# Two-layer graph network on one Trainium2 core: the bias of the second message layer moves from TensorE to the Vector engine, in a turn of eight groups

## The chip, the cores and the metric

One NeuronCore of a Trainium2 chip. The metric is the device time of one launch in microseconds (us), from host inputs in memory to the finished output. A group below is the unit of work of the stage in question: 128 windows (one for each partition) of four edges each.

## What is computed

The reference applies two graph layers to 12,500 nodes of 128 features, over 412,500 directed edges. The change is in the first layer's messages. Per edge:

```
edge_input = concat(x[row], x[col], edge_attr)
h    = silu(edge_input @ eW1 + eb1)
m_ij = silu(h @ eW2 + eb2)          # eb2: the bias that the change moves
agg  = segment_sum(m_ij, row)       # sums of messages by node
```

After that come the node update (two more dense layers) and a second layer that is two hops of weighted sums over the edges. None of that is touched.

## The kernel before, in words

The kernel is one program of several stages, each a block with its own semaphores: counting and sorting of the edges, a pass that writes each edge's first-layer part as a row to memory, the message stage with sums by node (the one of the change), the node update, and then twice a spread of rows and a gather with sums.

The message stage has GF = 960 groups. Group k is a gather of 128 runs of R = 4 edge rows, all of one block of 128 nodes. For it the engines do this:

- GpSimd (`gather`, line 1092) waits for the window numbers that the Vector engine copied (line 1106) and for the group four back to have left its buffer (`s_z`), then issues one indirect DMA (line 1099) into a ring of RING = 4 buffers `gat`.
- SyncE (`load`, line 1082) loads the block's node part `pt`, three bfloat16 pieces, in turns of four (line 1086).
- The Vector engine (`one_hot`, line 1124) turns the nodes' numbers of the group into offsets (line 1126), keeps the edge weights (1128), copies the next window number (1106), writes the one-hot matrices `hot` in float32, 128x512 (1133), and casts them to bfloat16, `hot_b` (1137). `add` (line 1139) adds a finished group's sums from PSUM to the block's row of `big_b`; the block's number is in a register, loaded by `numbers` (line 143) for four groups at once at the head of a turn.
- TensorE runs `transposes` (1207: four transposes of `hot_b`), `pre2` (1224: the bias, as a product of ones with a bfloat16 tile that holds the bias in three pieces, 512 columns; 1226: four float32 products with eW2, each issued as two instructions), `pre1` (1215: four transposes of gathered rows; 1218: three products with the node part) and `sums` (1234: four float32 products of one-hot with messages).
- ScalarE (line 1168) does three 128x512 passes a group: `copies` of the transposed one-hots (1173), `silu_msg` (1178, from PSUM after pre2) and `silu_hid` (1183, from PSUM after pre1).

No planner orders this: each engine's program is a loop over turns of four groups, unrolled, and the semaphores tie the engines. In TensorE's turn k the order is transposes(k+1), pre2(k-1), pre1(k), sums(k-1). ScalarE's is copies(k+1), silu_msg(k-1), silu_hid(k). The Vector engine's is numbers at the head of each fourth turn, then one_hot(k+2), add(k-1). transposes(k) waits for `hot_b` of k (`s_hot`), pre2(k) for hid of k (`s_hid`), silu_msg(k) for pre2(k) (`s_mp`), sums(k) for the message (`s_m`), add(k) for sums(k) (`s_ag`).

Ahead of the loop the Vector engine prepares the bias: memsets of its tile and of ones (1110, 1111), a chain of casts and subtractions that splits the float32 bias in three bfloat16 pieces (1116, 1118) and three copies of them into the tile (1121).

Of the kernel before, what the change touches and what calls it, by code (L numbers as in the profile page):

```python
# [5 lines left out]
P = 128  # L6
D = 128
# [6 lines left out]
CH = 4  # L14
# [41 lines left out]
def gnn(nc, n_nodes, n_edges, x, src, edges, w_node, b_node, w_edge, e_w2, e_b2, w_update, n_b2, b_hop, fc, bf, out):  # L56
# [39 lines left out]
    with ctx:  # L96
# [945 lines left out]
        with ExitStack() as st:  # L1042
# [7 lines left out]
            w_f = sb("w_f2", [P, D], stack=st)  # L1050
            w_part = sb("w_part2", [P, 3, D], bf16, stack=st)
            w2 = from_a(D)
            b2 = from_a(CH * D // 2).bitcast(bf16).rearrange("p (t f) -> p t f", f=D)
            ones = from_a(P // 2).bitcast(bf16)
# [3 lines left out]
            hot = from_a(RING * R * P).rearrange("p (r t s) -> p r t s", r=RING, t=R)  # L1058
            hot_b = from_a(R * P).bitcast(bf16).rearrange("p (u t s) -> p u t s", u=2, t=R)
            turned_sb = from_a(R * P).bitcast(bf16).rearrange("p (u e) -> p u e", u=2)  # L1060
            hid = from_a(2 * R * P).rearrange("p (u e) -> p u e", u=2)
            msg = from_a(2 * R * D).rearrange("p (u e) -> p u e", u=2)
# [3 lines left out]
            s_w, s_zero, s_wp = sem("e_weights"), sem("e_zeroed"), sem("e_weight_parts")  # L1066
# [7 lines left out]
            ZEROED = 3 + 3  # L1074
            block = st.enter_context(nc.Block())

            @block.sync
            def _(sp):
                sp.dma_start(w_f[:, :], e_b2.partition_broadcast(P)).then_inc(s_w, 16)
                sp.dma_start(w2[:, :], e_w2).then_inc(s_w, 16)  # L1080

                def load(i):
                    blocks = numbers(sp, s_row, i * RING, RING, NBR)
                    for r in range(RING):
                        wait(sp, s_z, i * RING + r - RING + 1)
                        sp.dma_start(pt[:, r, :, :].rearrange("p s f -> p (s f)"),
                                     p_v[bass.ds(blocks[r], 1), :, :].rearrange("b p f -> (b p) f")).then_inc(s_pt[r], 16)
                looped(sp, GF // RING, load)
# [14 lines left out]
            @block.vector  # L1103
            def _(v):
                def window(k, r):
                    v.tensor_copy(wix[:, r:r + 1], windows[:, bass.ds(k, 1)]).then_inc(s_wix, 1)

                for r in range(RING):
                    window(r, r)
                v.memset(b2[:, :, :], 0.0).then_inc(s_zero, 1)  # L1110
                v.memset(ones[:, :], 1.0).then_inc(s_zero, 1)
                v.memset(big_b[:, :, :], 0.0).then_inc(s_zero, 1)
                v.wait_ge(s_w, 32)
                v.wait_ge(s_zero, 3)
                for s in range(3):
                    v.tensor_copy(w_part[:, s, :], w_f[:, :]).then_inc(s_wp, 1)
                    v.wait_ge(s_wp, 2 * s + 1)
                    v.tensor_tensor(w_f[:, :], w_f[:, :], w_part[:, s, :], ALU.subtract).then_inc(s_wp, 1)
                    v.wait_ge(s_wp, 2 * s + 2)
                for s in range(3):  # L1120
                    v.tensor_copy(b2[32 * s:32 * s + 1, :, :], w_part[32 * s:32 * s + 1, s, :].unsqueeze(1).to_broadcast([1, CH, D])).then_inc(s_zero, 1)
                v.wait_ge(s_zero, ZEROED)

                def one_hot(k, i, r, last):
                    v.wait_ge(s_gat[r], i * 16 + 16)
                    v.tensor_scalar(f_rel[:, bass.ds(k, 1), :].rearrange("p a r -> p (a r)"), gat[:, r, :, D + 1], sgrp[:, bass.ds(k, 1)], None,
                                    ALU.subtract).then_inc(s_rel, 1)
                    v.tensor_copy(f_w[:, bass.ds(k, 1), :].rearrange("p a r -> p (a r)"), gat[:, r, :, D]).then_inc(s_kept, 1)
                    if not last:
                        window(k + RING, r)  # L1130
                    wait(v, s_ag, k - RING + 1)
                    v.wait_ge(s_rel, k + 1)
                    v.tensor_tensor(hot[:, r, :, :], f_rel[:, bass.ds(k, 1), :].rearrange("p a r -> p (a r)").unsqueeze(2).to_broadcast([P, R, P]),
                                    iota_n[:, :].unsqueeze(1).to_broadcast([P, R, P]), ALU.is_equal).then_inc(s_hot, 1)
                    wait(v, s_tp, k - 1)
                    v.wait_ge(s_hot, 2 * k + 1)
                    v.tensor_copy(hot_b[:, r % 2, :, :], hot[:, r, :, :]).then_inc(s_hot, 1)

                def add(k, r, block_):
                    v.wait_ge(s_ag, k + 1)  # L1140
                    into = big_b[:, bass.ds(block_, 1), :].rearrange("p a f -> p (a f)")
                    wait(v, s_add, k)
                    v.tensor_tensor(into, into, ps[:, SUMS + r % 2, 0:D], ALU.add).then_inc(s_add, 1)

                def before_last(i):
                    return isinstance(i, int) and i == GF // RING - 2

                def chunk(i):
                    first, last = isinstance(i, int) and i == 0, isinstance(i, int) and i == GF // RING - 1
                    skip = 1 if first else 0  # L1150
                    blocks = [None] * skip + numbers(v, s_row, i * RING - 1 + skip, RING - skip, NBR)
                    for r in range(RING):
                        k = i * RING + r
                        if not (last and r >= RING - 2):
                            one_hot(k + 2, i + (r + 2) // RING, (r + 2) % RING, last or (before_last(i) and r >= 2))
                        if not (first and r == 0):
                            add(k - 1, (r - 1) % RING, blocks[r])
                one_hot(0, 0, 0, False)
                one_hot(1, 0, 1, False)
                STEPS = GF // RING  # L1160
                chunk(0)
                with v.Fori(1, STEPS - 2) as i:
                    chunk(i)
                chunk(STEPS - 2)
                chunk(STEPS - 1)
                add(GF - 1, RING - 1, numbers(v, s_row, GF - 1, 1, NBR)[0])

            @block.scalar
            def _(act):
# [5 lines left out]
                def silu_msg(k, r):  # L1175
                    act.wait_ge(s_mp, k + 1)
                    wait(act, s_ag, k - 1)
                    act.activation(msg[:, r % 2, :], ps[:, PRE2 + r % 2, :], ACT.Silu).then_inc(s_m, 1)  # L1178
# [20 lines left out]
            def _(pe):  # L1199
                pe.wait_ge(s_w, 32)  # L1200
                pe.wait_ge(s_zero, ZEROED)
# [8 lines left out]
                def pre1(k, i, r):  # L1210
                    pe.wait_ge(s_cp, k + 1)
                    pe.wait_ge(s_pt[r], i * 16 + 16)
                    wait(pe, s_hid, k - 1)
                    for t in range(R):
                        pe.matmul(ps[:, PRE1 + r % 2, t * P:(t + 1) * P], gat[:, r, t, 0:D], ident[:, :], is_transpose=True,
                                  start=(t == 0), stop=False, skip_group_check=True)
                    for s in range(3):
                        last = pe.matmul(ps[:, PRE1 + r % 2, :], pt[:, r, s, :], turned_sb[:, r % 2, :], start=False, stop=(s == 2), skip_group_check=True)  # L1218
                    last.then_inc(s_z, 1)

                def pre2(k, r):
                    pe.wait_ge(s_hid, k + 1)
                    wait(pe, s_m, k - 1)
                    pe.matmul(ps[:, PRE2 + r % 2, :], ones[:, :], b2[:, :, :].rearrange("p t f -> p (t f)"), start=True, stop=False, skip_group_check=True)
                    for t in range(R):
                        last = pe.matmul(ps[:, PRE2 + r % 2, t * D:(t + 1) * D], hid[:, r % 2, t * P:(t + 1) * P], w2[:, :], start=False, stop=True,  # L1226
                                         skip_group_check=True)
                    last.then_inc(s_mp, 1)
# [8 lines left out]
                def chunk(i):  # L1237
                    last = isinstance(i, int) and i > 0
                    for r in range(RING):
                        k = i * RING + r  # L1240
                        first = isinstance(k, int) and k == 0
                        if not (last and r == RING - 1):
                            transposes(k + 1, (r + 1) % RING)
                        if not first:
                            pre2(k - 1, (r - 1) % RING)
                        pre1(k, i, r)
                        if not first:
                            sums(k - 1, (r - 1) % RING)
                transposes(0, 0)
                looped_to_last(pe, GF // RING, chunk)  # L1250
                pre2(GF - 1, RING - 1)
                sums(GF - 1, RING - 1)
# [594 lines left out]
```

## Time and profile before

| | us |
|---|---|
| median of 3 runs | 16996.11 |
| the three runs | 16941.49 to 17004.70 |
| the profiled execution, its own time | 16968.23 |
| its span, first to last instruction | 16966.5 |
| TensorE busy in the span | 10495.5 (62%) |
| Vector engine busy | 8896.9 (52%) |
| ScalarE busy | 5819.7 (34%) |
| GpSimd busy | 6741.8 (40%) |
| mean granted clock of TensorE | 0.781 of full |

Busy shares are means over stages with different limits, so they don't say what bounds the message stage; that has to be read inside it. PE is the matmul side of TensorE, PEld its weight loads, DVE the Vector engine, ACT ScalarE, POOL GpSimd. A merged row of the timeline shows the start of its first instruction and the time to the end of its last. Ends of matmuls are modelled. A row's duration is from the start of its results to their end, so the next instruction on the same engine may start before the row's end.

### The profile page before, as it was taken

To read this page: it belongs to the slowest core of one execution; us is meant where nothing else is said; L and a number is where in the kernel's file an instruction comes from. 1 tells how busy PE (TensorE), PEld (TensorE's weight loads), DVE (VectorE), ACT (ScalarE), POOL (GpSimd) and SP (SyncE) were. 2 spreads that over 40 slices of the span, in tenths; PEclk is the share of its full clock that TensorE was granted. 3 is DMA by queue.
4 is the path that set the end of the run, shared out by engine and by line. 5 is a ranking of instruction groups with operands and counts; after the bars stand their busy time and mean duration, and the time that the engine had idled before them with its cause. 6 is when DMAs were issued, how large, how long until landed. Compare 5 with 4: busy or idle time off the path is not lost. (4 is left out here: it accounts for less than half of the span.)

```text
span 16966.5 us, 338648 instructions
## 1 busy us (share of the span) xinstructions
PE 10495.5 (62%) x82777; PEld 9050.2 (53%) x83480; DVE 8896.9 (52%) x28703; ACT 5819.7 (34%) x12819; POOL 6741.8 (40%) x6544
## 2 busy tenths in 40 slices
PE   3413444444444444449999999788777778876664
PEld 2212333333333333348888888677666667765664
DVE  7995444444444444435555555455566655555556
ACT  1201222222222222225555555544455542234443
POOL 0214555555555555542222222100155640036664
PEclk9655555655655555579999999899988889988777
DMA  4321222222222222223333333288755564432223
GB/s 133 119 78 33 43 43 43 43 43 44 44 43 43 43 43 42 43 58 107 107 107 107 107 107 107 85 182 183 176 154 153 154 135 95 95 83 73 73 74 79
DMA packets 1900254, 1494.23 MB, mean 88 GB/s; under 512 B 593919, under 2 KB 1704191, under 8 KB 1900023
## 3 DMA queue, kind: packets, MB, share of 16 engines
q1 hardware_dynamic: 1530231, 769.82, 18.2%
q0 software_dynamic: 313472, 685.18, 17.6%
q10 hardware_dynamic: 56448, 37.89, 0.7%
q8 instruction: 61, 1.00, 0.0%
q14 instruction: 42, 0.34, 0.0%
HBM read 868.86 MB, written 623.37 MB: 88 GB/s over the span
## 5 line engine op out<-in xcount | busy, mean ns | idle before, releaser
L719 POOL DMA_INDIRECT rec<-edge_dr,ixr x3328 | 3310.0, 995 | 2892.3 <-DVE ixr L726 1941.5
L839 PE MATMUL ps<-big_a,turned 128*128 x9984 | 1543.2, 280 | 1882.2 <-issue 1881.7
L1631 ACT ACTIVATE late<-big_a,f_w 128x129 f32<-128x129 f32 (+1 forms) x5760 | 1647.3, 364 | 1772.1 <-remote 439.6
L839 PEld LDWEIGHTS ps<-big_a,turned 128*128 128x128 bf16 x9984 | 1029.4, 121 | 2088.4 <-issue 2051.4
L1575 POOL DMA_INDIRECT big_a<-hop_dr,j_wix x960 | 1190.1, 1240 | 1745.8 <-DVE j_wix L1582 1192.2
L1099 POOL DMA_INDIRECT big_a<-row_dr,wix x960 | 936.6, 976 | 2367.7 <-PE ps_e L1218 2329.8
L802 ACT ACTIVATE rows<-ps 128x512 f32<-128x512 f32 x832 | 499.6, 600 | 3982.2 <-DMA edge_dr<-ring 3282.9
L1575 POOL DMA_INDIRECT big_a<-hop_dr,g_wix x960 | 989.0, 1030 | 1885.7 <-DVE g_wix L1582 1225.7
L1649 PE MATMUL j_ps<-j_hot,late 128*65 128x128 f32 x7680 | 1116.1, 313 | 641.8 <-ACT late L1631 448.7
L1647 PE MATMUL g_ps<-late,g_hot 128*128 128x129 f32 x7680 | 1171.7, 322 | 495.0 <-DVE big_a L1603 232.7
L1649 PEld LDWEIGHTS j_ps<-j_hot,late 128*65 128x65 f32 x7680 | 1035.6, 163 | 722.2 <-ACT late L1631 346.0
L1647 PEld LDWEIGHTS g_ps<-late,g_hot 128*128 128x128 f32 x7680 | 1118.3, 233 | 548.4 <-issue 199.9
L780 DVE CAST big_b<-ps 128x4 f32 (+1 forms) x832 | 135.9, 163 | 2416.9 <-DMA late<-in_x 2379.7
L797 ACT ACTIVATE turned<-ps 128x1024 bf16<-128x1024 bf16 x832 | 854.2, 1027 | 1353.6 <-PE ps L824 1094.2
L837 PE MATMUL ps<-we,turned 128*128 128x128 bf16 x3328 | 914.4, 275 | 618.0 <-issue 511.2
L1234 PEld LDWEIGHTS ps_e<-big_a 128*128 128x128 f32 x7680 | 1000.5, 191 | 147.7 <-ACT big_a L1178 44.9
L822 PE MATMUL ps<-ident_b,hot_d 128*128 128x128 bf16 x3328 | 460.8, 275 | 986.9 <-issue 516.3
L1521 PE MATMUL f_ps<-big_b,f_hot 128*128 x6656 | 925.9, 282 | 186.4 <-ACT big_a L1507 74.2
L1521 PEld LDWEIGHTS f_ps<-big_b,f_hot 128*128 128x128 f32 x6656 | 837.2, 192 | 351.3 <-issue 335.8
L1226 PEld LDWEIGHTS ps_e<-big_a 128*128 128x128 f32 x7680 | 1008.7, 192 | 24.9
L1521 PE MATMUL i_ps<-big_a,i_hot 128*128 x6656 | 926.4, 282 | 152.2 <-ACT big_a L1507 73.3
L1234 PE MATMUL ps_e<-big_a 128*128 128x128 f32 x7680 | 1012.5, 275 | 0.8 <-ACT big_a L1178 0.7
(332 smaller groups left out, 22378.0 us busy)
## 6 DMA issues: line engine op xcount, KB each, us to landing
row_dr<-rows SPq DMA_DIRECT2D x832, 260.0 KB
hop_dr<-big_a SPq DMA_DIRECT2D x832, 258.0 KB, 4.6
hop_dr<-big_a SPq DMA_DIRECT2D x832, 130.0 KB, 4.8
big_a<-p_dr SPq DMA_DIRECT2D x960, 96.0 KB
ring<-in_edges SPq DMA_DIRECT2D x202, 320.0 KB, 3.5
rec<-edge_dr,ixr POOLq DMA_INDIRECT x3328
edge_dr<-ring SPq DMA_DIRECT2D x101, 320.0 KB, 3.8
big_a<-row_dr,wix POOLq DMA_INDIRECT x960
```

The costliest lines, as they stand in the source:

```text
L719: pool.indirect_dma_start(rec[:, r, t, :], None, edge_dr, bass.IndirectOffsetOnAxis(ap=ixr[:, r, t:t + 1], axis=0)).then_inc(s_rec[r], 16)
L797: act.activation(turned_sb[:, r % 2, :, :], turned_ps[r % 2], ACT.Copy).then_inc(s_cp, 1)
L837: pe.matmul(into, turned_sb[:, u, 1, t * P:(t + 1) * P], we[:, :], start=True, stop=False, skip_group_check=True)
L839: last = pe.matmul(into, turned_sb[:, u, 0, t * P:(t + 1) * P], q_tab[:, bass.ds(blocks[t], 1), s, :].rearrange("p a f -> p (a f)"), start ...
L1099: pool.indirect_dma_start(gat[:, r, :, :].rearrange("p t w -> p (t w)"), None, row_dr, bass.IndirectOffsetOnAxis(ap=wix[:, r:r + 1], axis= ...
L1226: last = pe.matmul(ps[:, PRE2 + r % 2, t * D:(t + 1) * D], hid[:, r % 2, t * P:(t + 1) * P], w2[:, :], start=False, stop=True, skip_group_ ...
L1234: last = pe.matmul(ps[:, SUMS + r % 2, 0:D], hot[:, r, t, :], msg[:, r % 2, t * D:(t + 1) * D], start=(t == 0), stop=(t == R - 1))
L1521: last = pe.matmul(ps[:, 2 + r % 2, t * P:(t + 1) * P], hot[:, r % 2, t * P:(t + 1) * P], from_[:, bass.ds(blocks[t], 1), :].rearrange("p ...
L1575: pool.indirect_dma_start(gat[:, r % AHEAD, :, :].rearrange("p t w -> p (t w)"), None, table, bass.IndirectOffsetOnAxis(ap=wix[:, r // AHE ...
L1631: act.activation(wgt[:, r % RING, t, :], gat[:, r % AHEAD, t, :], ACT.Copy, scale=f_w[:, bass.ds(k, 1), t]).then_inc(s_wgt, 1)
L1647: last = pe.matmul(ps[:, r % 8, 0:width], hot[:, r % RING, t, :], wgt[:, r % RING, t, :], start=(t == 0), stop=(t == R - 1))
L1649: last = pe.matmul(ps[0:width, r % 8, 0:P], wgt[:, r % RING, t, :], hot[:, r % RING, t, :], start=(t == 0), stop=(t == R - 1))
```

## The change

The bias `b2` becomes a float32 tile loaded by broadcast, and the Vector engine adds it: a new function `bias(k, r)` reads pre2's 128x512 result from PSUM, adds `b2` and writes a float32 tile `biased` (two buffers). silu_msg then reads `biased` in place of PSUM. The product on line 1224, the tile of ones and the preparation of the three pieces go. pre2 of group k now waits until bias of group k-2 has read the PSUM bank (`s_bias`), no longer for the message.

The turn of the Vector engine and of TensorE is eight groups (HOTS = 8, with eight one-hot buffers). The gather ring stays at four. The Vector engine's order in turn k is bias(k-1), one_hot(k+2), then at the head of the eight the register load for all eight, then add(k-3). TensorE's order is transposes(k+1), pre2(k-1), pre1(k), sums(k-2): the sums run two groups back, where they ran one back.

```diff
-            w_f = sb("w_f2", [P, D], stack=st)
-            w_part = sb("w_part2", [P, 3, D], bf16, stack=st)
+            HOTS = 2 * RING
             w2 = from_a(D)
-            b2 = from_a(CH * D // 2).bitcast(bf16).rearrange("p (t f) -> p t f", f=D)
-            ones = from_a(P // 2).bitcast(bf16)
+            b2 = from_a(D)
...
-            hot = from_a(RING * R * P).rearrange("p (r t s) -> p r t s", r=RING, t=R)
+            hot = from_a(HOTS * R * P).rearrange("p (r t s) -> p r t s", r=HOTS, t=R)
...
+            biased = from_a(2 * R * D).rearrange("p (u e) -> p u e", u=2)
...
-                for s in range(3):
-                    v.tensor_copy(w_part[:, s, :], w_f[:, :]).then_inc(s_wp, 1)
...
-                    v.tensor_tensor(w_f[:, :], w_f[:, :], w_part[:, s, :], ALU.subtract).then_inc(s_wp, 1)
...
+                def bias(k, r):
+                    v.wait_ge(s_mp, k + 1)
+                    wait(v, s_m, k - 1)
+                    v.tensor_tensor(biased[:, r % 2, :].rearrange("p (t f) -> p t f", f=D), ps[:, PRE2 + r % 2, :].rearrange("p (t f) -> p t f", f=D),
+                                    b2[:, :].unsqueeze(1).to_broadcast([P, R, D]), ALU.add).then_inc(s_bias, 1)
...
-                    blocks = [None] * skip + numbers(v, s_row, i * RING - 1 + skip, RING - skip, NBR)
-                    for r in range(RING):
-                        k = i * RING + r
-                        if not (last and r >= RING - 2):
-                            one_hot(k + 2, i + (r + 2) // RING, (r + 2) % RING, last or (before_last(i) and r >= 2))
+                    for r in range(HOTS):
+                        k = i * HOTS + r
                         if not (first and r == 0):
-                            add(k - 1, (r - 1) % RING, blocks[r])
+                            bias(k - 1, r - 1)
+                        if not (last and r >= HOTS - 2):
+                            one_hot(k + 2, i + (r + 2) // HOTS, (r + 2) % HOTS, last and r >= HOTS - 2 - RING)
+                        if r == 0:
+                            blocks = [None] * skip + numbers(v, s_row, i * HOTS - 3 + skip, HOTS - skip, NBR)
+                        if not (first and r < 3):
+                            add(k - 3, r - 3, blocks[r])
...
                 def silu_msg(k, r):
-                    act.wait_ge(s_mp, k + 1)
+                    act.wait_ge(s_bias, k + 1)
                     wait(act, s_ag, k - 1)
-                    act.activation(msg[:, r % 2, :], ps[:, PRE2 + r % 2, :], ACT.Silu).then_inc(s_m, 1)
+                    act.activation(msg[:, r % 2, :], biased[:, r % 2, :], ACT.Silu).then_inc(s_m, 1)
...
                 def pre2(k, r):
                     pe.wait_ge(s_hid, k + 1)
-                    wait(pe, s_m, k - 1)
-                    pe.matmul(ps[:, PRE2 + r % 2, :], ones[:, :], b2[:, :, :].rearrange("p t f -> p (t f)"), start=True, stop=False, skip_group_check=True)
+                    wait(pe, s_bias, k - 1)
...
-                        pre1(k, i, r)
-                        if not first:
-                            sums(k - 1, (r - 1) % RING)
+                        pre1(k, i, r)
+                        if not (first and r < 2):
+                            sums(k - 2, (r - 2) % HOTS)
```

## Rows read from the trace of the kernel before

**Rows 1.** Source line 1224 over the whole run: durations min/median/max, first and last start

```profile
L1224 PE MATMUL ps_e<-big_a x960: 379/379/606, 7461.7 to 10730.5; 128*128 128x512 bf16 x192
```

**Rows 2.** Busy time by stretch: length, PE, PEld, DVE, ACT, POOL, then clock, DMA, GB/s

```profile
7461.70:10730.50 3268.80, 3187.28 (x26365) 2863.13 (x26845) 1664.01 (x5735) 1717.75 (x2876) 932.71 (x956) 1.00 0.39 107
```

**Rows 3.** Timeline of TensorE, turns of the stage: start us, us, engine, line, operation

```profile
9003.46 0.40 PE L1207 MATMUL ps_e<-ident_b,big_a 128*128 128x128 bf16 x4 [0.21 <-DVE big_a L1137]
9003.69 0.38 PE L1224 MATMUL ps_e<-big_a 128*128 128x512 bf16 x1
9003.91 1.05 PE L1226 MATMUL ps_e<-big_a 128*128 128x128 f32 x8
9004.80 0.60 PE L1215 MATMUL ps_e<-ident,big_a 128*128 128x128 f32 x4
9005.23 0.81 PE L1218 MATMUL ps_e<-big_a 128*128 128x512 bf16 x3
9005.88 1.05 PE L1234 MATMUL ps_e<-big_a 128*128 128x128 f32 x8
9006.77 0.39 PE L1207 MATMUL ps_e<-ident_b,big_a 128*128 128x128 bf16 x4
...
9017.06 0.40 PE L1207 MATMUL ps_e<-ident_b,big_a 128*128 128x128 bf16 x4 [0.21 <-issue]
9017.30 0.38 PE L1224 MATMUL ps_e<-big_a 128*128 128x512 bf16 x1
```

**Rows 4.** Timeline of the Vector engine, the head of a turn of four and the next

```profile
9007.08 0.29 DVE L1143 TENSOR_TENSOR big_b<-big_b,ps_e 128x128 f32 x1 [2.00 <-PE ps_e L1234]
9007.36 0.43 DVE L1126 TENSOR_SCALAR f_rel<-big_a,late 128x4 f32 x1
...
9007.83 0.69 DVE L1133 TENSOR_TENSOR big_a<-f_rel,iota_n 128x512 f32<-128x512 f32 x1
9008.56 0.43 DVE L1137 CAST big_a<-big_a 128x512 bf16<-128x512 f32 x1
...
9013.69 0.29 DVE L1143 TENSOR_TENSOR big_b<-big_b,ps_e 128x128 f32 x1 [1.62 <-PE ps_e L1234]
9015.42 0.23 DVE L1126 TENSOR_SCALAR f_rel<-big_a,late 128x4 f32 x1 [1.45 <-issue]
...
9016.58 0.43 DVE L1137 CAST big_a<-big_a 128x512 bf16<-128x512 f32 x1
```

**Rows 5.** Timeline of ScalarE in the same turns

```profile
9005.00 0.60 ACT L1178 ACTIVATE big_a<-ps_e 128x512 f32<-128x512 f32 x1 [0.51 <-PE ps_e L1226]
9006.08 0.60 ACT L1183 ACTIVATE big_a<-ps_e 128x512 f32<-128x512 f32 x1 [0.49 <-PE ps_e L1218]
```

**Rows 6.** Groups by line, node update stage: Vector engine's addition from PSUM

```profile
L1325 DVE TENSOR_TENSOR big_a<-ps,big_a 128x512 f32<-128x512 f32 x26 | 18.0, 692 | 33.6 <-PE ps L1396 33.6
```

**Rows 7.** Timeline of the Vector engine in the last gather stage, sixteen registers loaded a turn

```profile
15833.25 0.69 DVE L1591 TENSOR_TENSOR j_hot<-f_rel,iota_n 128x512 f32<-128x512 f32 x1
15833.86 0.25 DVE L1594 TENSOR_SCALAR late<-big_a,f_w 128x65 f32<-128x65 f32 x1
15834.94 0.28 DVE L1603 TENSOR_TENSOR big_b<-big_b,j_ps 65x128 f32 x1 [0.83 <-issue]
```

**Rows 8.** Timeline of the Vector engine, last one-hot before the loop

```profile
7460.23 0.22 DVE L1126 TENSOR_SCALAR f_rel<-big_a,late 128x4 f32<-128x4 f32 x1
...
7460.50 0.68 DVE L1133 TENSOR_TENSOR big_a<-f_rel,iota_n 128x512 f32<-128x512 f32 x1
```

**Rows 9.** Timeline of the Vector engine ahead of the loop, first and last of the preparation

```profile
7452.74 0.23 DVE L1116 CAST w_part<-w_f 128x128 bf16<-128x128 f32 x1
...
7454.50 0.91 DVE L1121 COPY big_a<-w_part 1x512 bf16<-1x512 bf16 x3
```

**Rows 10.** Busy time by stretch: the first spread stage, a part of the first gather stage

```profile
11000.00:12000.00 1000.00, 843.24 (x6105) 706.85 (x6197) 517.73 (x695) 408.12 (x685) 0.00 (x0) 0.99 0.83 180
...
13400.00:13800.00 400.00, 280.63 (x1856) 267.39 (x1856) 240.73 (x725) 212.50 (x695) 239.16 (x232) 0.83 0.57 153
```

More of the change, by code:

```diff
@@ L1065, in gnn @@
             PRE1, PRE2, SUMS = 2, 4, 6
-            s_w, s_zero, s_wp = sem("e_weights"), sem("e_zeroed"), sem("e_weight_parts")
+            s_w, s_zero, s_bias = sem("e_weights"), sem("e_zeroed"), sem("e_biased")
             s_wix, s_rel, s_hot = sem("e_windows"), sem("e_rel"), sem("e_hot")
@@ L1073, in gnn @@
             p_v = p_dr.rearrange("(b p) f -> b p f", p=P)
-            ZEROED = 3 + 3
             block = st.enter_context(nc.Block())
@@ L1078, in _ @@
             def _(sp):
-                sp.dma_start(w_f[:, :], e_b2.partition_broadcast(P)).then_inc(s_w, 16)
+                sp.dma_start(b2[:, :], e_b2.partition_broadcast(P)).then_inc(s_w, 16)
                 sp.dma_start(w2[:, :], e_w2).then_inc(s_w, 16)
@@ L1109, in _ @@
                     window(r, r)
-                v.memset(b2[:, :, :], 0.0).then_inc(s_zero, 1)
-                v.memset(ones[:, :], 1.0).then_inc(s_zero, 1)
                 v.memset(big_b[:, :, :], 0.0).then_inc(s_zero, 1)
                 v.wait_ge(s_w, 32)
-                v.wait_ge(s_zero, 3)
-                for s in range(3):
-                    v.tensor_copy(w_part[:, s, :], w_f[:, :]).then_inc(s_wp, 1)
-                    v.wait_ge(s_wp, 2 * s + 1)
-                    v.tensor_tensor(w_f[:, :], w_f[:, :], w_part[:, s, :], ALU.subtract).then_inc(s_wp, 1)
[L1119 to L1122, printed above, removed]
+                v.wait_ge(s_zero, 1)
                 def one_hot(k, i, r, last):
-                    v.wait_ge(s_gat[r], i * 16 + 16)
-                    v.tensor_scalar(f_rel[:, bass.ds(k, 1), :].rearrange("p a r -> p (a r)"), gat[:, r, :, D + 1], sgrp[:, bass.ds(k, 1)], None,
+                    g = r % RING
+                    v.wait_ge(s_gat[g], i * (HOTS // RING * 16) + (r // RING + 1) * 16)
+                    v.tensor_scalar(f_rel[:, bass.ds(k, 1), :].rearrange("p a r -> p (a r)"), gat[:, g, :, D + 1], sgrp[:, bass.ds(k, 1)], None,
                                     ALU.subtract).then_inc(s_rel, 1)
-                    v.tensor_copy(f_w[:, bass.ds(k, 1), :].rearrange("p a r -> p (a r)"), gat[:, r, :, D]).then_inc(s_kept, 1)
+                    v.tensor_copy(f_w[:, bass.ds(k, 1), :].rearrange("p a r -> p (a r)"), gat[:, g, :, D]).then_inc(s_kept, 1)
                     if not last:
-                        window(k + RING, r)
-                    wait(v, s_ag, k - RING + 1)
+                        window(k + RING, g)
+                    wait(v, s_ag, k - HOTS + 1)
                     v.wait_ge(s_rel, k + 1)
@@ L1143, in add @@
                     v.tensor_tensor(into, into, ps[:, SUMS + r % 2, 0:D], ALU.add).then_inc(s_add, 1)
-                def before_last(i):
-                    return isinstance(i, int) and i == GF // RING - 2
+                STEPS = GF // HOTS
                 def chunk(i):
-                    first, last = isinstance(i, int) and i == 0, isinstance(i, int) and i == GF // RING - 1
-                    skip = 1 if first else 0
-                    blocks = [None] * skip + numbers(v, s_row, i * RING - 1 + skip, RING - skip, NBR)
-                    for r in range(RING):
-                        k = i * RING + r
-                        if not (last and r >= RING - 2):
-                            one_hot(k + 2, i + (r + 2) // RING, (r + 2) % RING, last or (before_last(i) and r >= 2))
-                        if not (first and r == 0):
-                            add(k - 1, (r - 1) % RING, blocks[r])
+                    first, last = isinstance(i, int) and i == 0, isinstance(i, int) and i == STEPS - 1
+                    skip = 3 if first else 0
+                    for r in range(HOTS):
+                        k = i * HOTS + r
+                        if not (first and r == 0):
+                            bias(k - 1, r - 1)
[5 more added lines that the diff above has]
+                            add(k - 3, r - 3, blocks[r])
                 one_hot(0, 0, 0, False)
                 one_hot(1, 0, 1, False)
[L1160 to L1166, printed above, removed]
+                looped_to_last(v, STEPS, chunk)
+                bias(GF - 1, HOTS - 1)
+                blocks = numbers(v, s_row, GF - 3, 3, NBR)
+                for k in range(3):
+                    add(GF - 3 + k, k - 3, blocks[k])
             @block.scalar
@@ L1200, in _ @@
                 pe.wait_ge(s_w, 32)
-                pe.wait_ge(s_zero, ZEROED)
+                pe.wait_ge(s_zero, 1)
                 def transposes(k, r):
@@ L1211, in pre1 @@
                     pe.wait_ge(s_cp, k + 1)
-                    pe.wait_ge(s_pt[r], i * 16 + 16)
+                    g = r % RING
+                    pe.wait_ge(s_pt[g], i * (HOTS // RING * 16) + (r // RING + 1) * 16)
                     wait(pe, s_hid, k - 1)
                     for t in range(R):
-                        pe.matmul(ps[:, PRE1 + r % 2, t * P:(t + 1) * P], gat[:, r, t, 0:D], ident[:, :], is_transpose=True,
+                        pe.matmul(ps[:, PRE1 + r % 2, t * P:(t + 1) * P], gat[:, g, t, 0:D], ident[:, :], is_transpose=True,
                                   start=(t == 0), stop=False, skip_group_check=True)
                     for s in range(3):
-                        last = pe.matmul(ps[:, PRE1 + r % 2, :], pt[:, r, s, :], turned_sb[:, r % 2, :], start=False, stop=(s == 2), skip_group_check=True)
+                        last = pe.matmul(ps[:, PRE1 + r % 2, :], pt[:, g, s, :], turned_sb[:, r % 2, :], start=False, stop=(s == 2), skip_group_check=True)
                     last.then_inc(s_z, 1)
@@ L1222, in pre2 @@
                     pe.wait_ge(s_hid, k + 1)
-                    wait(pe, s_m, k - 1)
-                    pe.matmul(ps[:, PRE2 + r % 2, :], ones[:, :], b2[:, :, :].rearrange("p t f -> p (t f)"), start=True, stop=False, skip_group_check=True)
+                    wait(pe, s_bias, k - 1)
                     for t in range(R):
-                        last = pe.matmul(ps[:, PRE2 + r % 2, t * D:(t + 1) * D], hid[:, r % 2, t * P:(t + 1) * P], w2[:, :], start=False, stop=True,
-                                         skip_group_check=True)
+                        last = pe.matmul(ps[:, PRE2 + r % 2, t * D:(t + 1) * D], hid[:, r % 2, t * P:(t + 1) * P], w2[:, :], start=True, stop=True)
                     last.then_inc(s_mp, 1)
@@ L1237, in chunk @@
                 def chunk(i):
[L1238 to L1243, printed above, removed]
-                        if not first:
-                            pre2(k - 1, (r - 1) % RING)
+                    first, last = isinstance(i, int) and i == 0, isinstance(i, int) and i > 0
+                    for r in range(HOTS):
+                        k = i * HOTS + r
+                        if not (last and r == HOTS - 1):
+                            transposes(k + 1, (r + 1) % HOTS)
+                        if not (first and r == 0):
+                            pre2(k - 1, (r - 1) % HOTS)
                         pre1(k, i, r)
-                        if not first:
-                            sums(k - 1, (r - 1) % RING)
+                        if not (first and r < 2):
+                            sums(k - 2, (r - 2) % HOTS)
                 transposes(0, 0)
-                looped_to_last(pe, GF // RING, chunk)
-                pre2(GF - 1, RING - 1)
-                sums(GF - 1, RING - 1)
+                looped_to_last(pe, GF // HOTS, chunk)
+                pre2(GF - 1, HOTS - 1)
+                sums(GF - 2, HOTS - 2)
+                sums(GF - 1, HOTS - 1)
         with ExitStack() as st:
```

## The prediction

> **What bounds the stage now.** I read the stage's bounds first. The product that goes runs 960 times, its first start at 7461.7 and its last at 10730.5 [rows 1]: 3268.8 us for 959 steps, so a group takes 3.409 us. Then busy time in that stretch: TensorE has work for 3187.28 of 3268.80 us, 97.5%, at full granted clock, while DVE has 51% and ACT 53% [rows 2]. So TensorE bounds the stage, nearly. The timeline of a turn shows how nearly. Start to start it is transposes 0.23, bias product 0.22, pre2 0.89, pre1 0.43 and 0.65, sums 0.89, which is 3.31 from 9003.46 to 9006.77 [rows 3]. The fourth turn is longer: the four from 9003.46 to 9017.06 take 13.60, so if three are 3.31 the last is 3.67. The Vector engine shows why. At the head of its four it issues its next instruction 1.73 us after the add (9013.69 to 9015.42) for the register load and the branch, ends the cast at 9016.58 + 0.43 = 17.01, and TensorE's transposes start at 17.06 [rows 3, 4]. Three turns in four are TensorE's own; in one it waits some 0.37 us for a late one-hot.
>
> **The change, part by part.** I sum it against the profiled execution (16968.23); the median of the runs shown is 28 us above it, 16996.11.
>
> *Removed: the bias product.* 0.22 us of TensorE's turn; by itself its floor becomes 3.31 - 0.22 = 3.09.
>
> *Removed: the preparation.* From 7452.74 to 7454.50 + 0.91 = 7455.41 on the path ahead of the loop [rows 9]: -2.7 us, call it -3.
>
> *Moved: the register load.* It stands now behind the cast of the one-hot, once in eight groups. Elsewhere in this kernel, sixteen numbers behind a one-hot cost 15834.94 - 15833.25 = 1.69 us from that one-hot's start to the add [rows 7], no more than the four here with their branch. So the add comes at the latest 1.7 us after the cast's start. The next thing on DVE is bias, which must wait for TensorE anyway. With the times worked out below (cast starts 2.72 after pre2's first product, the next pre2 begins at 3.49 and its bias at 4.58), the add would start by 4.42 and bias could start by 4.62. That is 0.04 late at worst, once in eight: nothing. The 0.37 per four groups goes. If this cover went, it would cost at most what it costs now.
>
> *Added: the bias on DVE, and it is in front.* This decides. In turn k DVE does bias(k-1), one_hot(k+2), add(k-3), and the next thing that TensorE does after its turn k is transposes(k+2), then pre2(k). So there is a loop of waits that has to close once a group: pre2(k-1), bias(k-1), one_hot(k+2), transposes(k+2), pre2(k). Before, DVE's one-hot hung on the sums of the turn before and had a turn of slack. The links, from the start of pre2's first float32 product:
>
> - pre2 to its modelled end: 1.05 [rows 3].
> - to the start of bias: 0.04. ACT starts at 9005.00 after the end at 9004.96 [rows 3, 5]. The add starts 0.15 after its product (9006.93 to 9007.08) [rows 3, 4], but its address is in a register and bias's isn't. Bounds 0.04 and 0.15.
> - bias: 692 ns for the same shape with PSUM [rows 6]. The next instruction starts earlier: 0.61 after the start of a 0.69 addition [rows 7]. With a wait behind it the distance is 0.73 (9007.83 to 9008.56) [rows 4]. The next one waits for a gather long landed, so 0.60. Bounds 0.60 and 0.73.
> - offsets to one-hot: 0.27 where nothing of the loop delays it [rows 8], 0.47 where the small instructions are slow (L1126 at 0.43) [rows 4]. DVE's instructions can be prepared while bias runs, so I take 0.30. Bounds 0.27 and 0.47.
> - one-hot to cast 0.73, cast 0.43 [rows 4].
> - cast to the transposes 0.05 (9017.01 to 9017.06), transposes to what follows 0.24 (9017.30) [rows 3, 4].
> - what follows is now a float32 product, whose weights take longer to load than those of the product that goes. The trace doesn't show this pair. I add 0.05, between 0 and 0.14.
>
> Sum 1.05 + 0.04 + 0.60 + 0.30 + 0.73 + 0.43 + 0.05 + 0.24 + 0.05 = 3.49 us a group. Lower bounds give 3.41, all upper ones at once 3.99.
>
> *ACT.* silu_msg now starts after bias: 1.09 + 0.69 + 0.04 = 1.82, and silu_hid(k) right behind it. With 0.6 for each [rows 5] hid is ready at 3.02, and pre2(k) begins at 3.49. Covered by 0.4. If DVE's chain shrank to TensorE's floor, this would be next, at about 3.1.
>
> *Sums a group later, eight one-hot buffers.* Sums(k-2) need a message that was finished in the turn before, so TensorE goes straight from pre1 to sums, is done at 0.89 + 0.43 + 0.65 + 0.89 = 2.86 and idles until 3.20 [rows 3]. Add(k-3) waits for nothing. GpSimd's gather hangs on pre1 as before, and the one-hot that needs it is later than before: nothing. SyncE's loads hang on pre1 too: nothing.
>
> So 3.49 replaces 3.409: (3.49 - 3.409) x 960 = +78, and -3 for the preparation, +75 us. Against the profiled execution that is 17,043, against the median 17,071; I name 17,060. TensorE's saved 0.22 and the saved register wait are both given back to a chain through DVE.
>
> **Rule against row.** In the first spread stage TensorE is 84% busy, in pieces with gaps of part of a microsecond, and the granted clock is 0.99, which is nearly always 2.4 GHz [rows 10]. My turn has it busy 2.86 + 0.2 of 3.49, so I leave the clock at full. The Trainium skill (TensorE: Matmul & The Clock Gate, A second HAM failure mode: psum-queue depth-cycling) says that short idle times of TensorE between groups of matmuls can make its clock swing between half and full. By that rule this change, which puts one idle gap in each group, could lose far more than it moves; it is the last rival.
>
> **The rivals.** About 0.5% (85 us) is what a measurement of this kernel can tell from no change.
>
> *Slower: DVE falls behind after its wait.* The chain is mine with the dear ends of two links: bias starts 0.15 after pre2, and the small instructions take the 0.47 that they show beside a gather's issue, or half of that surplus. That is 3.49 + 0.11 + 0.04 to 0.17 = 3.64 to 3.77, +219 to +344 us, some 17,215 to 17,340. For it: those are the loop's own rows [rows 4]. Against it: both rows have an instruction with a register address or a waiting sequencer in front, and here 0.6 us of bias covers the preparation. It decides from 3.50 a group on, and my sum is only 0.01 below that. Chance 0.20.
>
> *Faster: TensorE stays the bound.* If the one-hot for the next transposes didn't really hang on this turn's bias, or the links overlapped more than the rows show, the turn falls to 3.09 + 0.05 = 3.14: -258 - 3, or 16,735. For it: TensorE is 97.5% busy and loses 7% of its turn. Against it: the program order on DVE and the wait of the transposes, which leave no way around bias. Chance 0.10.
>
> *Slower: the clock drops.* In a part of the gather stage with TensorE at 70% busy the clock is 0.83, a third of the time at 1.2 GHz [rows 10]. pre2 and transposes (1.2 of the chain) would take double in that third, +0.4 a group: 17,440. Chance 0.04.
>
> **How the numbers follow.** My forecast has 0.66: 16,950 to 17,120, of it 0.44 within 0.5% of before, 0.20 above and 0.02 below, as the sum lies 10 us under that line and its open ends are mostly upward. With the rivals: faster 0.02 + 0.10 = 0.12, same 0.44, slower 0.20 + 0.20 + 0.04 = 0.44. The range goes from 16,950, the lower bounds of the links less the spread of the runs, to 17,235, which takes in most of the first rival; left out are the fast rival (0.10), the clock (0.04) and the top of the slow one (0.06).
>
> **What would show it.** Right: steps of pre2 to pre2 near 3.49, all eight of a turn alike; TensorE idle 0.3 to 0.4 ahead of each group's transposes, put down to the cast; DVE idle only before the bias, with pre2 as releaser; TensorE's busy share near 0.89 at clock 1.00; a gap between L1137 and the add once in eight that delays no bias. Wrong: steps near 3.15 with TensorE back to back; a long step once in eight (the load isn't covered); a clock below 1.00 in the stage; silu_hid as the last thing that pre2 waits for.

## The result and the profile after

| | before | after |
|---|---|---|
| median us (8 runs each) | 16969.69 | 17150.43 |
| lowest to highest | 16941.49 to 17004.70 | 17128.83 to 17191.63 |
| profiled execution, own time | 16968.23 | 17138.23 |
| span | 16966.5 | 17136.6 |

The ratio over all runs is 1.0109 (of the two medians alone 1.0107), 95% interval 1.0095 to 1.0123: slower by 1.1%. The forecast was 17,060, slower by 0.4%, with chances of 0.44 for a time that can't be told from before and 0.12 for a faster one. The time lies inside the range (16,950 to 17,235), but the size is almost three times the one forecast.

Source lines have moved: pre2's products are now 1222, sums 1229, transposes 1203, gathered rows' transposes 1212, node products 1215; on DVE the bias is 1131, offsets 1115, one-hot 1122, cast 1126, add 1138; on ACT silu_msg is 1174 and silu_hid 1179. First the stage's bounds and its busy time, from the source line of pre2 and the stretch of the stage of the kernel after (columns as in [rows 1, 2]):

```profile
L1222 PE MATMUL ps_e<-big_a x7680: 275/275/377, 7442.3 to 10878.8; 128*128 128x128 f32 x197
```

```profile
7442.30:10878.80 3436.50, 3157.24 (x25406) 2734.45 (x25886) 2129.01 (x6697) 1640.78 (x2876) 992.67 (x956) 1.00 0.37 101
```

The stage takes 3436.5 us where it took 3268.8 [rows 1, 2]: +167.7, beside +170.1 us for the span. (It also starts 19.4 us sooner, and what follows it takes 21.8 us longer; nobody changed those stages but for the preparation of the bias.) A group takes 3436.5 / 959 = 3.583 us, from 3.409. TensorE's busy share falls from 97.5% to 91.9%, and the clock stays at full. Now one turn of the Vector engine and of TensorE in the timeline of the kernel after, which answer to [rows 3, 4]:

```profile
9005.77 0.69 DVE L1131 TENSOR_TENSOR big_a<-ps_e,big_a 128x512 f32<-128x512 f32 x1 [1.24 <-PE ps_e L1222]
9006.38 0.22 DVE L1115 TENSOR_SCALAR f_rel<-big_a,late 128x4 f32 x1
...
9006.70 0.69 DVE L1122 TENSOR_TENSOR big_a<-f_rel,iota_n 128x512 f32<-128x512 f32 x1
9007.43 0.43 DVE L1126 CAST big_a<-big_a 128x512 bf16<-128x512 f32 x1
```

```profile
9004.62 1.11 PE L1222 MATMUL ps_e<-big_a 128*128 128x128 f32 x8
...
9006.65 1.05 PE L1229 MATMUL ps_e<-big_a 128*128 128x128 f32 x8
9007.91 0.40 PE L1203 MATMUL ps_e<-ident_b,big_a 128*128 128x128 bf16 x4 [0.21 <-DVE big_a L1126]
9008.15 1.11 PE L1222 MATMUL ps_e<-big_a 128*128 128x128 f32 x8
```

Follow the loop once round: pre2 from 9004.62 to 9005.73, bias at 9005.77, offsets 9006.38, one-hot 9006.70, cast 9007.43 to 9007.86, transposes 9007.91 after an idle TensorE, pre2 again at 9008.15. That is 3.53 us, and it is the loop of waits of the prediction. (From the start of the sums to the transposes is 1.26 us, of which the sums need 0.89 [rows 3], so TensorE stands still for 0.37; the row shows 0.21, because the sums' modelled end is later.) The other thing to see is the head of a turn of eight, in the Vector engine's timeline after:

```profile
8987.81 0.69 DVE L1131 TENSOR_TENSOR big_a<-ps_e,big_a 128x512 f32<-128x512 f32 x1 [1.33 <-PE ps_e L1222]
...
8989.40 0.43 DVE L1126 CAST big_a<-big_a 128x512 bf16<-128x512 f32 x1
8991.61 0.29 DVE L1138 TENSOR_TENSOR big_b<-big_b,ps_e 128x128 f32 x1 [1.78 <-issue]
8991.81 0.68 DVE L1131 TENSOR_TENSOR big_a<-ps_e,big_a 128x512 f32<-128x512 f32 x1
```

The add comes 2.21 us after the cast's start (I had 1.7), and the next bias comes 4.00 us after the last one in place of 3.53, with no wait for TensorE in front of it: the register load made it late. After that, steps are about 3.5 again. Averaged by place in the eight over 800 groups (80 to 879) of the same trace, the step that holds the load is 4.00 and the other seven are 3.45 to 3.55 from pre2 to pre2. The mean of all, 3.583, is 0.05 above the loop.

### The profile page after: what moved, and what is told of

Its sections match the earlier page's. It is cut to its first block and busy times, and to the rows that moved or that the text cites. A ratio compares the mean times of both kernels' runs of the same rounds, so it can differ in the third digit from the quotient of the medians.

```text
span 17136.6 us, 337650 instructions
## 1 busy us (share of the span) xinstructions
PE 10462.8 (61%) x81817; PEld 8917.7 (52%) x82520; DVE 9355.5 (55%) x29652; ACT 5747.7 (34%) x12819; POOL 6829.5 (40%) x6544
## 5 line engine op out<-in xcount | busy, mean ns | idle before, releaser
L1097 POOL DMA_INDIRECT big_a<-row_dr,wix x960 | 996.5, 1038 | 2470.7 <-PE ps_e L1215 2111.2
L1570 POOL DMA_INDIRECT big_a<-hop_dr,j_wix x960 | 1225.9, 1277 | 1726.4 <-DVE j_wix L1577 1191.0
L1131 DVE TENSOR_TENSOR big_a<-ps_e,big_a 128x512 f32<-128x512 f32 x960 | 663.3, 691 | 1060.0 <-PE ps_e L1222 1056.7
L1229 PEld LDWEIGHTS ps_e<-big_a 128*128 128x128 f32 x7680 | 1002.5, 191 | 144.5 <-issue 22.6
L1222 PE MATMUL ps_e<-big_a 128*128 128x128 f32 x7680 | 1065.7, 282 | 0.5 <-ACT big_a L1179 0.5
```

The source lines that it names most:

```text
L1097: pool.indirect_dma_start(gat[:, r, :, :].rearrange("p t w -> p (t w)"), None, row_dr, bass.IndirectOffsetOnAxis(ap=wix[:, r:r + 1], axis= ...
L1229: last = pe.matmul(ps[:, SUMS + r % 2, 0:D], hot[:, r, t, :], msg[:, r % 2, t * D:(t + 1) * D], start=(t == 0), stop=(t == R - 1))
L1570: pool.indirect_dma_start(gat[:, r % AHEAD, :, :].rearrange("p t w -> p (t w)"), None, table, bass.IndirectOffsetOnAxis(ap=wix[:, r // AHE ...
```

## The experiments

All ratios are to the kernel before on the same chip. The experiments ran on three chips, where the kernel before took 0.3%, 1.0% and 1.2% less than the times above. So ratios and the stage's own length (from first to last pre2 instruction, divided by 959) are compared, and the absolute times of the expectations are to be read through their ratio. The stage's own steps do compare: in the traces of the three kernels that keep the product, TensorE's shortest step (mean by place in the turn) is 3.305 us each time, though the whole differs by 1% and more. Theory: the loop through bias and one-hot, plus a register load that isn't covered. Rivals: TensorE slowed by something else, DVE's busy time, the price of eight registers or of the later sums.

### 1. One-hot ahead of the bias

```diff
                         k = i * HOTS + r
-                        if not (first and r == 0):
-                            bias(k - 1, r - 1)
                         if not (last and r >= HOTS - 2):
                             one_hot(k + 2, i + (r + 2) // HOTS, (r + 2) % HOTS, last and r >= HOTS - 2 - RING)
+                        if not (first and r == 0):
+                            bias(k - 1, r - 1)
```

> The changed kernel with the Vector engine's order in a turn as one_hot(k+2), bias(k-1), add(k-3): the bias no longer stands ahead of the one-hot that the next transposes wait for. The register load stays behind the bias. Theory (a loop of waits through bias and one-hot sets 3.53 us a group): the loop opens, TensorE's own turn of 0.23 + 0.95 + 0.43 + 0.65 + 0.89 = 3.15 us is the bound in seven groups of eight; the 1.86 us register load makes the next bias some 0.75 us late once in eight, so 3.25 us a group on average, some 155 us under the kernel before, 16,815. Rival (TensorE is slowed by something else than this order, such as the Vector engine's reads of PSUM or its busy time): a group stays near 3.5 us, 17,100 to 17,150.

Measured: ratio 1.0006 (0.9996 to 1.0017), 3.425 us a group. The order gives back most of the loss, so the order was most of the loss; but it falls short of the 3.25 expected. Neither theory named why; it is taken up in 3.

### 2. The register load from a multiple of four

The block numbers are loaded from a table in on-chip memory. The edit loads twelve of them from a multiple of four, 8i-4, and uses the middle eight.

```diff
-                            blocks = [None] * skip + numbers(v, s_row, i * HOTS - 3 + skip, HOTS - skip, NBR)
+                            blocks = [None] * 3 + numbers(v, s_row, 0, 5, NBR) if first else numbers(v, s_row, i * HOTS - 4, 12, NBR)[1:9]
```

> The changed kernel, with the registers loaded from a multiple of four numbers: twelve numbers from 8i-4, of which the middle eight are used, in place of eight from 8i-3. Theory (a register load that does not begin at a multiple of four numbers costs about 0.23 us for each number; one that does costs about 0.27 us for each four): the load takes 0.85 us in place of 1.86, the once-in-eight late turn goes, 3.53 us a group, some 115 us over the kernel before, 17,085. Rival (a load costs by its count of numbers): twelve take 2.8 us, the late turn grows by 0.9 us, +110 us to the changed kernel, 17,260. Second rival (the late turn comes from a gather that lands late): no change, 17,150.

Measured: ratio 1.0065 (1.0048 to 1.0081), 3.529 us a group, as the theory had it: the step that holds the load falls from 4.00 to 3.55, and the mean is now the loop's own 3.53. The two rivals expected 17,260 and no change, and fall. The same head of a turn in this kernel's Vector engine timeline: add 1.20 us after the cast, and the bias waits for TensorE again.

```profile
9018.54 0.43 DVE L1126 CAST big_a<-big_a 128x512 bf16<-128x512 f32 x1
9019.74 0.29 DVE L1138 TENSOR_TENSOR big_b<-big_b,ps_e 128x128 f32 x1 [0.77 <-issue]
9020.49 0.69 DVE L1131 TENSOR_TENSOR big_a<-ps_e,big_a 128x512 f32<-128x512 f32 x1 [0.46 <-PE ps_e L1222]
```

The same idea in the kernel before, eight numbers from 4i-4 in place of four from 4i-1:

```diff
-                    blocks = [None] * skip + numbers(v, s_row, i * RING - 1 + skip, RING - skip, NBR)
+                    blocks = [None] + numbers(v, s_row, 0, 3, NBR) if first else numbers(v, s_row, i * RING - 4, 8, NBR)[3:7]
```

> The kernel before with nothing but its register load changed: eight numbers from 4i-4, of which the last four are used, in place of four from 4i-1. Theory (alignment sets the price): the load takes 0.59 us in place of 0.97, the late turn in four shrinks from 3.67 to about 3.31 us, 88 us less, 16,880. Rival (price by count): eight take 1.86 us, the late turn grows by 0.9 us, 215 us more, 17,185.

Measured: ratio 0.9949 (0.9932 to 0.9965), which is -87 us on 16,970, and 3.320 us a group. Twice as many numbers in less time: the fourth step of each turn falls from 3.68 to 3.32 us, and the other three stay (3.31 to 3.33). The load's own record in the sequencer (source line of the load, stretch inside the stage, min/median/max ns), one fence each for the kernel before (4 numbers from 4i-1), after (8 from 8i-3), the even load (12 from 8i-4), this one (8 from 4i-4), and the first gather stage of the kernel before (16 from 16i-4):

```profile
L144 DVEq TENSOR_LOAD <-late x198: 959/967/977, 7608.5 to 10295.8; - x198
```

```profile
L144 DVEq TENSOR_LOAD <-late x94: 1853/1857/1866, 7613.6 to 10279.8; - x94
```

```profile
L144 DVEq TENSOR_LOAD <-late x96: 850/853/862, 7606.4 to 10288.7; - x96
```

```profile
L144 DVEq TENSOR_LOAD <-late x204: 594/597/602, 7600.1 to 10297.5; - x102
```

```profile
L144 DVEq TENSOR_LOAD <-late x48: 1097/1102/1116, 12401.2 to 13694.7; - x48
```

From a multiple of four it is 597, 853, 1102 ns for 8, 12, 16 numbers: 252 ns for each four. From elsewhere 967 and 1857 ns for 4 and 8: 222 ns for each one. The same traces hold single loads that bear this out: four numbers from a multiple of four at the end of a gather stage took 350 ns (three traces), three from 957 took 750, one from 959 took 310. All the cheap ones are whole fours. The first load of the stage starts at 0 but isn't one, and it wasn't cheap: three numbers took 1001 ns, five took 841.

The Trainium skill (Runtime: NRT & Kernel Launch, Instruction fetch mechanics) gives some 200 ns a register even in bulk, and speaks of the register loads that the runtime adds to a launch. These here are the kernel's own. Those that start off a multiple of four lie near it (222 ns); for the others the measurement decides, 63 ns a register.

### 3. Both, and the gather ring

Both edits of 1 and 2 together:

> Both edits together. Theory: neither the order nor the load holds TensorE, 3.15 us in all turns, 250 us under the kernel before, 16,720, TensorE busy over 97% of the stage. Rival (ScalarE's chain pre2, bias, silu_msg, silu_hid becomes the bound): 3.25 to 3.35 us a group, 16,820 to 16,910, with pre2 waiting for silu_hid.

Measured: ratio 0.9972 (0.9961 to 0.9982), 3.370 us a group. The 3.15 of the theory is missed. The rival came near the size (3.25 to 3.35) and named the path on which TensorE waits, but not what makes it late. Some of the waits of this kernel inside the stage (us in total, times, longest):

```profile
DVE f_rel L1115 <- DMA big_a<-row_dr,wix: 774.3, 803, 4.1
...
PE ps_e L1222 <- ACT big_a L1179: 29.3, 59, 1.4
```

The Vector engine waits 774 us for the gather to land, in nearly every group, and the bias is queued behind that wait on the same engine:

```profile
9007.05 0.23 DVE L1115 TENSOR_SCALAR f_rel<-big_a,late 128x4 f32 x1 [0.73 <-DMA big_a<-row_dr,wix]
...
9008.57 0.69 DVE L1131 TENSOR_TENSOR big_a<-ps_e,big_a 128x512 f32<-128x512 f32 x1
```

The offsets start after 0.73 us of waiting for the gather, and the bias behind the one-hot's cast, without waiting for TensorE. From the bias the delay goes through ScalarE's two silus to pre2, which is the wait for L1179 above. In the kernel of experiment 1 the wait for the gather was 654.6 us, which fits its staying above 3.25. In the kernel after the same wait was 4.1 us in the whole run: there the loop had made everything so late that four buffers sufficed. TensorE's busy share would have hidden all this: in this kernel it is 97.6% of a stretch of the stage (2733.76 of 2800 us), as the theory expected, at 3.370 us a group. So eight buffers for gathered rows, node parts and window numbers, in both orders. The edit also puts ScalarE's, GpSimd's and SyncE's loops in turns of eight, which isn't shown here and wasn't tried by itself. Its core:

```diff
-            HOTS = 2 * RING
+            HOTS, GR = 2 * RING, 2 * RING
...
-            wix = sb("wix", [P, RING], i32, stack=st)
-            gat = from_a(RING * R * ROW).rearrange("p (r t w) -> p r t w", r=RING, t=R)
-            pt = from_a(RING * 3 * D // 2).bitcast(bf16).rearrange("p (r s f) -> p r s f", r=RING, s=3)
+            wix = sb("wix", [P, GR], i32, stack=st)
+            gat = from_a(GR * R * ROW).rearrange("p (r t w) -> p r t w", r=GR, t=R)
+            pt = sb("pt_e", [P, GR * 3 * D // 2], stack=st)[:, :].bitcast(bf16).rearrange("p (r s f) -> p r s f", r=GR, s=3)
...
-                        wait(pool, s_z, k - RING + 1)
+                        wait(pool, s_z, k - GR + 1)
...
-                        window(k + RING, g)
+                        window(k + GR, g)
```

> One-hot first, even load, and eight buffers (in place of four) for gathered rows, node parts and window numbers, so gathers are issued four groups earlier. Theory (with the loop through bias opened, what holds the Vector engine is the landing of the gather, behind which the bias is queued): no wait for the gather, 3.15 to 3.2 us a group, ratio to the kernel before 0.985 to 0.988. Rival (ScalarE's chain pre2, bias, silu_msg, silu_hid has no slack and sets 3.36 by itself): ratio stays at 0.997.

Measured: ratio 0.9872 (0.9854 to 0.9889), 3.176 us a group. Faster than before by 1.3%, and by 2.3% than the changed kernel. Busy time in a stretch of its stage (columns as in [rows 2]):

```profile
7600.00:10300.00 2700.00, 2698.60 (x22957) 2443.99 (x22955) 1911.07 (x5951) 1454.90 (x2550) 891.01 (x851) 1.00 0.41 115
```

TensorE is busy for 2698.60 of 2700 us. As a busy share that proves little, but in this stretch the trace has no wait of the Vector engine for a gather any more, and next to none of pre2's weights for silu_hid (0.2 us, once). TensorE is the bound again, on its shorter turn (3.15 us forecast; 3.15 to 3.18 in six steps of eight, 3.21 and 3.27 in the other two). ScalarE's chain therefore has room, and the rival falls.

> Control: bias first as in the changed kernel, even load, and the eight buffers. Theory (the loop through bias is the bound there, the gather has landed long before): 3.53 us a group as with four buffers, ratio 1.0065. Rival (earlier gathers help whatever the order): 3.4 us or less, ratio 1.0 or below.

Measured: ratio 1.0051 (1.0031 to 1.0071), 3.489 us a group. Earlier gathers don't rescue the bias-first order. Of the 0.04 us that a group does gain, 0.03 is in the step from offsets to one-hot. In both kernels it takes either 0.26 or 0.32 us, by place in the turn; its mean over 800 groups is 0.27 here and 0.30 with four buffers. Why was not tried.

### 4. An idle addition, behind the add or behind the bias

Each group does one more 128x512 addition of zeros on the Vector engine, and nobody reads its result. Behind the bias the edit is this; the other kernel has the same lines behind add(k-3).

```diff
                             bias(k - 1, r - 1)
+                        if not (first and r == 0):
+                            v.wait_ge(s_idle, k)
+                            v.tensor_tensor(idle[:, :], idle2[:, :], idle2[:, :], ALU.add).then_inc(s_idle, 1)
```

> The changed kernel with one more 128x512 float32 addition a group on the Vector engine, whose result nobody reads, behind add(k-3). Theory (the loop of waits through bias and one-hot is the bound, and the Vector engine has 1.24 us to spare ahead of each bias): hidden in seven groups of eight; in the eighth, where the register load has used the spare time, up to 0.6 us: 0 to 70 us over the changed kernel, 17,150 to 17,220. Rival (the Vector engine's busy time is the bound): 0.6 us in each group, 580 us more, 17,730.

> The same additional addition, but between bias(k-1) and one_hot(k+2). Theory: it lies in the loop, each group grows by its 0.60 us, 580 us over the changed kernel, 17,730. Rival (the one-hot has slack as it had before, and the loss is elsewhere): as behind the add, 17,150 to 17,220.

Measured: behind the add 1.0149 (1.0103 to 1.0195), 3.659 us a group; behind the bias 1.0437 (1.0393 to 1.0482), 4.181 us. Against the 3.583 of the changed kernel that is +0.08 and +0.60. The same instruction costs its whole 0.60 us inside the loop and nearly nothing outside it. The 0.08 comes from the head of the eight, where the load has used the spare time: averaged by place, that one step grows from 4.00 to 4.60, the other seven by 0.02 at most, and 0.60 / 8 is 0.08. Busy time of DVE isn't the bound. The Vector engine's timeline of the second kernel shows the instruction in the loop, one group 4.12 us:

```profile
9002.80 0.69 DVE L1136 TENSOR_TENSOR big_a<-ps_e,big_a 128x512 f32<-128x512 f32 x1 [1.24 <-PE ps_e L1230]
9003.41 0.68 DVE L1157 TENSOR_TENSOR idle<-idle 128x512 f32<-128x512 f32 x1
...
9006.92 0.69 DVE L1136 TENSOR_TENSOR big_a<-ps_e,big_a 128x512 f32<-128x512 f32 x1 [1.25 <-PE ps_e L1230]
```

### 5. The turn of eight alone

The changed kernel with pre2's bias as TensorE's product again (and its preparation), no bias on DVE, silu_msg from PSUM; the turn of eight, the uneven load behind the one-hot and the later sums stay. The core of the edit:

```diff
-                        if not (first and r == 0):
-                            bias(k - 1, r - 1)
...
-                    wait(pe, s_bias, k - 1)
+                    wait(pe, s_m, k - 1)
+                    pe.matmul(ps[:, PRE2 + r % 2, :], ones[:, :], b2[:, :, :].rearrange("p t f -> p (t f)"), start=True, stop=False, skip_group_check=True)
```

> The changed kernel's turn of eight, its uneven register load behind the one-hot, and its sums a group later, but the bias as TensorE's product as before, with its preparation and no bias on the Vector engine. Theory (the move of the bias, put first, is the whole loss; the turn of eight with nothing on the loop hides even the 1.86 us load): TensorE's 3.31 us in every group, 95 us under the kernel before, ratio 0.9945. Rival (eight registers and the later sums cost by themselves): late turns once in eight, 3.36 us or more, ratio 0.997 or above.

Measured: ratio 0.9956 (0.9939 to 0.9972), 3.316 us a group. So the turn of eight and the later sums are a gain by themselves, because without the bias in the loop even a 1.86 us load is hidden. In this kernel, too, the Vector engine waits for gathers (1118.7 us in 2700), and it costs nothing: all steps are 3.31 to 3.33. A long wait matters only where something that TensorE needs is queued behind it. The move of the bias alone is the way from 3.316 to 3.583: +0.27 us a group, and the gain of the turn of eight hid a third of it.

## Why the prediction was right and wrong

- **What bounds the stage before:** right. Shrinking the late turn's load took the mean from 3.409 to 3.320 and the whole by 87 us, near the 88 expected.
- **The loop through bias and one-hot:** right in mechanism, and shown by three kernels: an addition in it costs 0.60, one outside it 0.08, and opening it gives most of the loss back at once. TensorE was 92% busy (0.89 forecast) and stood still for 0.37 before each group's transposes (0.3 to 0.4 forecast).
- **Its links:** right to 0.01, which the single turn above doesn't show. Over the same 800 groups of the kernel after: pre2 to bias 1.15 (median; I had 1.14, with 0.05 for the weight load), bias to offsets 0.61 (0.60), offsets to one-hot 0.30 (0.30), one-hot to cast 0.72 (0.73), cast to transposes 0.48 (0.48), transposes to pre2 0.23 (0.24). Together that is about 3.50, where I had 3.49.
- **All eight of a turn alike:** wrong by a little. The loop without the load's delay has a mean of 3.529 (experiment 2). Most of what is missing to 3.50 lies in the first two biases of an eight, which start 0.09 later behind pre2 than the others (the wait of 1.33 above, in place of 1.24): 0.02 a group. What delays them wasn't tried. Together with the links this is 0.04 x 960 = 38 us, and enough to cross the 0.5% line, which my own sum missed by 10 us.
- **The register load, the step that failed:** "Elsewhere in this kernel, sixteen numbers behind a one-hot cost" 1.69 us "no more than the four here", and therefore "That is 0.04 late at worst, once in eight: nothing." I took from two rows that a load's price hardly hangs on its count. The two loads differ in something else: sixteen began at a multiple of four, four didn't. Eight from 8i-3 took 1.86 us. The bias at the head came some 0.45 late (a step of 4.00 against 3.55 with the even load), and the mean rose from 3.53 to 3.583, 0.054 x 960 = 52 us. It was also a cover that I had found to have no room: 0.04 late by my own sum, on a price that I hadn't bounded from above. (The 0.20 in that sum from the add to the bias came true, but no row that I named shows it; rows 4 have 0.28 behind an add.)
- **Together:** 78 + 38 + 52 = 168 us in the stage, as measured. With -3 for the preparation 165, against 170 in the span. From the copies of the first windows to the first pre2 it took 23.7 us before and 20.5 after, so the -3 is about right.
- **The rivals:** the first slow one (3.64 to 3.77) had neither the size, 3.583, nor the cause: bias started at the cheap 0.04, and the small instructions were not slow (0.22). Its lower end was also added up wrong: half of the surplus of 0.17 gives 3.69. TensorE as the bound didn't come: it idled before each transposes, as said. The clock stayed at full (1.00) with TensorE 92% busy and a gap in each group, so the Trainium skill's rule on short idle times (TensorE: Matmul & The Clock Gate, A second HAM failure mode: psum-queue depth-cycling) didn't act here.
- **What was covered:** ScalarE's later silu, SyncE's loads and GpSimd's gathers cost nothing, as said. But the gather was covered only because the loop was slow; with the loop open it was the next bound, at 3.37 (the forecast had named ScalarE's chain as the next, at about 3.1).
- **The sign:** the chances gave slower 0.44, no more than same, and the named time stood inside 0.5%. With the load's price open on top, slower was the likelier side.

## What to carry to other kernels

Moving work from a full engine to one with half its time free is judged by order, not by busy share: find the loop of waits that closes once an iteration, and put the new instruction behind what the bound engine waits for next. The same bias, behind the one-hot and with the two covers it then needs (an even register load, a deeper gather ring), gave 1.3% where in front it cost 1.1%. And when a loop opens, look for what its slowness had been hiding.

## What the runs showed of the hardware

- A register load from on-chip memory by the Vector engine's sequencer costs about 252 ns for each four numbers if it starts at a multiple of four of the table and takes whole fours (597, 853, 1102 ns for 8, 12, 16), and about 222 ns for each number if it starts elsewhere (967 and 1857 ns for 4 and 8). Two counts were measured at both kinds of start: eight, 597 against 1857 ns, and four, 350 against 967. Why the start matters isn't shown.
- SyncE's loads of the same table, all from multiples of four, took 298 ns for four numbers (kernel after) and 524 for eight (the kernel with eight buffers): 226 ns for four more.
- pre2's eight float32 instructions take 1.11 us right behind the transposes (128 columns, kernel after) and 1.05 us right behind the bias product (512 columns, kernel before), both bfloat16. These are modelled ends, but the next instruction moves with them (0.95 against 0.89 from start to start).
